# A routed convolution, attention and mixture-of-experts block: second layers in fp32, maxima in two halves, chores moved

**Trace summary.** How to read it: one execution, slowest core, us unless ns; L and a number is a source line. 1 busy time by engine, 2 the same in 40 slices (tenths; PEclk the granted TensorE clock), 3 DMA queues, 4 the chain that set the end, 5 groups by cost and what they waited for, 6 DMA issues and landing times.

```text
span 1484.9 us, 30140 instructions
## 1 busy us (share of the span) xinstructions
PE 1137.8 (77%) x11061; PEld 706.3 (48%) x11061; DVE 772.0 (52%) x2246; ACT 749.7 (50%) x1526; POOL 697.6 (47%) x709
## 2 busy tenths in 40 slices
PE   1173358865988788869897789878896989788978
PEld 1172254323743576347734574347634763452455
DVE  6355137524762476428752676248642864385153
ACT  0262340542556555755476555655575557523846
POOL 3454540530547454654456354735475544430357
PEclk9985586775889898978998898889898999886989
DMA  7474341136311822163314631272116330300000
GB/s 178 143 222 136 107 126 21 31 86 186 88 38 47 218 83 61 31 143 121 110 36 94 180 104 35 66 205 81 56 33 160 112 99 21 77 12 2 23 13 12
DMA packets 109744, 133.58 MB, mean 90 GB/s; under 512 B 63414, under 2 KB 71943, under 8 KB 109597
## 3 DMA queue, kind: packets, MB, share of 16 engines
q1 hardware_dynamic: 101405, 119.06, 29.7%
q0 software_dynamic: 8192, 12.60, 3.1%
HBM read 101.23 MB, written 29.98 MB: 88 GB/s over the span
## 4 chain that ended last, share of the span: by engine, by line
PE 34%; POOL 16%; DVE 15%; DMA 13%; issue 10%; SPq 4%; ACT 3%; DVEq 2%; POOLq 1%; ACTq 0%
PE ps_y L677 11%; PE ps_u L677 8%; PE ps_r L677 7%; POOL xs_dram L654 7%; DVE mpart L1292 7%; POOL ygot L641 6%; PE ps_m L677 5%; DMA qk_dram<-qk_hl 4%; PE ps_m L693 2%; DMA rsum_dram<-rsum 2%; DMA rb<-rsum_dram 2%; POOL hidl L665 2%; DVE xtok L1094 1%; DVE yt L1310 1%; SPq L489 1%
## 5 line engine op out<-in xcount | busy, mean ns | idle before, releaser
L665 POOL TENSOR_TENSOR hidl<-hid,hidh 128x512 f16<-128x512 f32 x336 | 386.8, 1166 | 501.5 <-ACT hidh L966 500.3
L965 ACT ACTIVATE hid<-ps_u 128x512 f32<-128x512 f32 x336 | 198.2, 590 | 266.8 <-PE ps_u L677 234.7
L1292 DVE TENSOR_REDUCE mpart<-ps_r 128x1 f32<-128x512 f32 (+2 forms) x576 | 285.2, 549 | 43.5 <-PE ps_r L677 30.7
L677 PE MATMUL ps_r<-ks,qs 96*128 96x512 f16 (+2 forms) x576 | 194.0, 383 | 120.4 <-DVE mpart L1292 70.9
L641 POOL DMA_INDIRECT ygot<-y_dram,slots x128 | 123.7, 967 | 162.0 <-DMA y_dram<-ysort 87.5
L966 ACT ACTIVATE hidh<-ps_u 128x512 f16<-128x512 f32 x336 | 197.6, 588 | 0.0
L989 ACT ACTIVATE probs<-ps_r 128x512 f32<-128x512 f32 (+3 forms) x352 | 152.3, 508 | 35.5 <-PE ps_r L677 35.4
L677 PE MATMUL ps_y<-probs,vaug 128*32 128x512 f32 (+3 forms) x1152 | 167.9, 517 | 1.8 <-ACT probs L989 1.8
L654 POOL DMA_INDIRECT xs_dram<-xtok,slots x128 | 131.8, 1030 | 49.1 <-issue 36.7
L677 PEld LDWEIGHTS ps_r<-ks,qs 96*128 96x128 f16 x576 | 59.2, 107 | 183.1 <-DVE mpart L1292 124.3
L677 PE MATMUL ps_u<-xch,w1c 97*128 97x512 f16 x384 | 133.4, 433 | 5.0 <-ACT hidh L966 3.8
(11 more groups left out here) (206 smaller groups left out, 2051.5 us busy)
## 6 DMA issues: line engine op xcount, KB each, us to landing
wring<-wq_dram SPq DMA_DIRECT2D x184, 336.0 KB, 3.6
y_dram<-ysort SPq DMA_DIRECT2D x40, 192.0 KB, 2.6
qk_dram<-qk_hl SPq DMA_DIRECT2D x32, 192.0 KB, 5.1
rb<-rsum_dram SPq DMA_DIRECT2D x24, 256.0 KB, 4.2
qs<-qk_dram SPq DMA_DIRECT2D x24, 192.0 KB, 4.8
ks<-qk_dram SPq DMA_DIRECT2D x24, 192.0 KB, 4.8
xtok<-in_x_dram SPq DMA_DIRECT2D x8, 384.0 KB, 5.3
out_dram<-xtok SPq DMA_DIRECT2D x8, 384.0 KB, 2.9
```

The costliest lines, as they stand in the source:

```text
L665: g.tensor_tensor(hidl[:, grp.k % 2, s.j, 0:w], hid[:, s.j, 0:w], hidh[:, grp.k % 2, s.j, 0:w], ALU.subtract).then_inc(hl_ready, 1)
L677: return nc.tensor.matmul(dst, lhsT, rhs, start=start, stop=stop, skip_group_check=True)
L965: a.activation(hid[:, j, 0:w], bank[:, 0:w], ACT.Gelu, scale=1.0 / WS)
L1292: v.tensor_reduce(mpart[:, h, i, part:part + 1], ps_r[k % 3][:, 0:w], AX, ALU.max).then_inc(mx_free, 1)
```

**Starting point.**

| of the profiled execution | value |
|---|---|
| its own time / its span | 1486.69 us / 1484.9 us |
| busy: PE, DVE, ACT, POOL | 1137.8, 772.0, 749.7, 697.6 us |
| mean granted clock of TensorE | 0.845 of full |
| chain that ended last, by engine | PE 34%, POOL 16%, DVE 15%, DMA 13%, issue 10% |
| low part of the hidden layer, POOL (L665) | 336 times, 386.8 us, 1166 ns each |
| second gelu, to f16, ACT (L966) | 336 times, 197.6 us, 588 ns each |
| gathers, POOL (L641) | 128 times, 123.7 us, 967 ns each |
| scatters, POOL (L654) | 128 times, 131.8 us, 1030 ns each |
| row maxima, DVE (L1292) | 576 times, 285.2 us, 549 ns each |
| weights of a block (DMA) | 184 transfers, 336.0 KB each |

**Reference program.**

```python
def conv(x):                                  # B,H,W,D = 8,32,32,96; E,HID,O = 8,384,96; TOP_K = 2
    logits = einsum('bhwd,de->bhwe', x, Wg) + bg
    gates = softmax(where(top-2 of logits, logits, -inf))
    h = gelu(einsum('bhwd,edf->bhwef', x, W1) + b1, approximate=False)
    y = einsum('bhwef,efo->bhweo', h, W2) + b2
    return einsum('bhweo,bhwe->bhwo', y, gates)

def attn(x):                                  # N_HEAD = 6, hd = 16, T = 1024
    q, k, v = split(x @ w_attn.T + b_attn)
    att = softmax(causal(q @ k.T / sqrt(hd)))
    return (att @ v) @ w_proj.T + b_proj

def ffn(x):                                   # 4 experts, HID = 384, TOP_K = 2
    probs = softmax(x @ gate_w + gate_b)
    masked = (probs of the top 2) / (their sum + 1e-9)
    h = gelu(einsum('bsd,edh->ebsh', x, w1) + b1, approximate=False)
    y = einsum('ebsh,ehd->ebsd', h, w2) + b2
    return einsum('bse,ebsd->bsd', masked, y)

x = x + conv(group_norm(x))
t = tokens(x)
t = t + attn(layer_norm(t))
t = t + ffn(layer_norm(t))
```

**Modification.** The second layers take the hidden layer and the weights in fp32: one bias matmul and three fp32 matmuls per block, no second gelu and no subtraction, and no split of W2 at the start. The weights of a block come in two transfers (W1's rows alone, W2 in fp32). The maxima are finished in two halves (heads 0 to 2, heads 3 to 5); those 20 of them that come last now lie in phase s, on two banks of their own, and the scores of phase s turn through three banks in place of five. The products q and k have banks of their own in place of the shared one. ScalarE issues the stores of the sorted results. Chores are moved to other slots: the normalisation and routing of the next image to earlier slots of phase a, the first scatter ahead of the gathers, the sums and their inverse later in phase c, the weight fetches one block at a time over phases s and c.

```diff
-MAX_C = 26
+MAX_C, MAX_A = 20, 52
...
-IN_S = [(0, "exp_c", 0, -2), *ROUTE, (2, "gather", 0, 0), (2, "gather", 1, 0),
-        (5, "route_c", 0, -2), (6, "route_c", 1, -2), (7, "route_c", 2, -2), (8, "route_c", 3, -2),
-        (10, "merge", 0, 0), (11, "ln1", 0, 0), (11, "scatter", 0, 1), (11, "scatter", 1, 1), (13, "ln1_apply", 0, 0),
-        (16, "merge", 1, 0), (16, "gate_a", 0, 1), (17, "ln1", 1, 0), (17, "scatter", 2, 1), (17, "scatter", 3, 1),
-        (19, "ln1_apply", 1, 0), (21, "x1_turn", 0, 0), (24, "x1_turn", 1, 0)]
-IN_C = [(0, "sums", 0, -1), (1, "qk", 0, 0), (2, "xs_load", 0, 1), (3, "qk", 1, 0), (5, "qk", 2, 0), (7, "qk", 3, 0),
-        (8, "sum_inverse", 0, -1), (9, "val", 0, 0), (11, "val", 1, 0),
-        *maxima_at(15, TC * GC - 1, 0, MAX_C, 0), *fetches(range(12, 28, 2)),
-        (14, "normalise_y", 0, -1), (15, "normalise_y", 1, -1),
-        *sorted_in(range(13, 31, 3), 1), (27, "project", 0, -1), (30, "project", 1, -1)]
+NORM = [(6, "x_turn", 0, 1), (8, "x_turn", 1, 1), (9, "gn_stats", 0, 1), (11, "gn_mean", 0, 1),
+        (13, "gn_spread", 0, 1), (15, "gn_apply", 0, 1), (17, "logits_a", 0, 1), (18, "route_a", 0, 1),
+        (19, "route_a", 1, 1), (20, "route_a", 2, 1), (22, "rank", 0, 1)]
...
+IN_S = [(0, "exp_c", 0, -2), (0, "exp_a", 0, 1), (0, "scatter", 0, 1), *maxima_at(0, 7, MAX_A, MAXU, -1),
+        (8, "maxima", 1, -1), (1, "gather", 0, 0), (1, "gather", 1, 0),
+        (2, "route_c", 0, -2), (9, "route_c", 1, -2), (9, "route_c", 2, -2), (10, "route_c", 3, -2),
+        (12, "merge", 0, 0), (13, "ln1", 0, 0), (14, "scatter", 1, 1), (16, "ln1_apply", 0, 0),
+        (19, "merge", 1, 0), (19, "ln1", 1, 0), (20, "scatter", 2, 1), (20, "scatter", 3, 1),
+        (23, "ln1_apply", 1, 0), (24, "x1_turn", 0, 0), *fetches(range(10, 26, 2))]
+IN_C = [(0, "x1_turn", 1, 0), (2, "xs_load", 0, 1), (2, "gate_a", 0, 1),
+        (2, "qk", 0, 0), (3, "qk", 1, 0), (4, "qk", 2, 0), (5, "qk", 3, 0), (6, "stack", 0, 0), (6, "stack", 1, 0),
+        (7, "val", 0, 0), (9, "val", 1, 0), (8, "sums", 0, -1), (10, "x_load", 0, 2), (13, "sum_inverse", 0, -1),
+        *maxima_at(15, TC * GC - 1, 0, MAX_C, 0), *fetches(range(14, 30, 2), 8),
+        (19, "normalise_y", 0, -1), (21, "normalise_y", 1, -1),
+        *sorted_in(range(11, 27, 3), 1), (28, "project", 0, -1), (31, "project", 1, -1)]
...
-        soft_banks = ps_r + ps_u
+        soft_banks = [ps_r[0]] + ps_u
...
                 mm(out, select[:], b2, True, False)
                 for j in range(HT):
-                    for part in range(2):
-                        mm(out, hidh[:, n % 2, j, tok], w2[:, j, part, :], False, False)
-                if i == 0:
-                    pe.wait_ge(hl_ready, HT * grp.k)
-                for j in range(HT):
-                    last = mm(out, hidl[:, n % 2, j, tok], w2[:, j, 0, :], False, j == HT - 1)
+                    last = mm(out, hid[:, n % 2, j, tok], w2[:, j, :], False, j == HT - 1)
...
-                a.activation(hid[:, j, 0:w], bank[:, 0:w], ACT.Gelu, scale=1.0 / WS)
-                a.activation(hidh[:, grp.k % 2, j, 0:w], bank[:, 0:w], ACT.Gelu, scale=1.0 / WS).then_inc(h_ready, 1)
+                a.activation(hid[:, grp.k % 2, j, 0:w], bank[:, 0:w], ACT.Gelu, scale=1.0 / WS).then_inc(h_ready, 1)
...
-                    if s.up and s.j < HT:
-                        w = P * len(QUADS[s.up.n]) if not s.up.moe else CH
-                        pool.wait_ge(h_ready, HT * grp.k + s.j + 1)
-                        g.tensor_tensor(hidl[:, grp.k % 2, s.j, 0:w], hid[:, s.j, 0:w], hidh[:, grp.k % 2, s.j, 0:w],
-                                        ALU.subtract).then_inc(hl_ready, 1)
...
-                sp.dma_start(wring[:, s, :], wq_dram[bass.ds(e, 1)].rearrange("a p f -> p (a f)")
+                sp.dma_start(wring[0:B2 + 2, s, 0:W1_COLS], w1q_dram[bass.ds(e, 1)].rearrange("a p f -> p (a f)")
+                             ).then_inc(w_in[s], 16)
+                sp.dma_start(wring[:, s, W1_COLS:].bitcast(F32), w2q_dram[bass.ds(e, 1)].rearrange("a p f -> p (a f)")
                              ).then_inc(w_in[s], 16)
```

More of the change, by code:

```diff
@@ L42 @@
 W1_COLS = 2 * HID
-W2_COLS = HT * 2 * D
+W2_COLS = HT * D * 2
 W_COLS = W1_COLS + W2_COLS
-XBUFS = 4
+XBUFS = 5
 YBUFS = 3
@@ L50 @@
 MAXU = len(MAX_UNITS)
+HALF_MAX = MAXU // 2
+MCOL = 32
 STEPS = len(SOFT_STEPS)
@@ L134, with fetches @@
-IN_C = [(0, "sums", 0, -1), (1, "qk", 0, 0), (2, "xs_load", 0, 1), (3, "qk", 1, 0), (5, "qk", 2, 0), (7, "qk", 3, 0),
-        (8, "sum_inverse", 0, -1), (9, "val", 0, 0), (11, "val", 1, 0),
-        *maxima_at(15, TC * GC - 1, 0, MAX_C, 0), *fetches(range(12, 28, 2)),
-        (14, "normalise_y", 0, -1), (15, "normalise_y", 1, -1),
-        *sorted_in(range(13, 31, 3), 1), (27, "project", 0, -1), (30, "project", 1, -1)]
+def fetches(slots, first=0):
+    return [(slot, "prefetch", first + n, 1) for n, slot in enumerate(slots)]
@@ new lines @@
+NORM = [(6, "x_turn", 0, 1), (8, "x_turn", 1, 1), (9, "gn_stats", 0, 1), (11, "gn_mean", 0, 1),
+        (13, "gn_spread", 0, 1), (15, "gn_apply", 0, 1), (17, "logits_a", 0, 1), (18, "route_a", 0, 1),
+        (19, "route_a", 1, 1), (20, "route_a", 2, 1), (22, "rank", 0, 1)]
+IN_A = [(6, "store", 0, -3), (1, "ln2", 0, -2), (2, "ln2", 1, -2),
+        (5, "ln2_apply", 0, -2), (7, "ln2_apply", 1, -2), (10, "x2_turn", 0, -2), (12, "x2_turn", 1, -2),
+        (15, "logits_c", 0, -2), *maxima_at(0, 13, MAX_C, HALF_MAX, -1), (14, "maxima", 0, -1),
+        *maxima_at(16, 27, HALF_MAX, MAX_A, -1), *NORM]
@@ L151, in schedule @@
         in_a = [(0, "x_load", 0, 1), (1, "load_w", 0, None),
[L152 to L154 removed]
+                (0, "split_w1", 0, None), *NORM]
+        in_s = [*((3, "scatter", n, 1) for n in range(4)), (3, "exp_a", 0, 1), (3, "ones", 0, None),
+                *((4 + n, "split_w1", 1 + n, None) for n in range(3)),
                 (10, "xs_load", 0, 1), (10, "x_load", 0, 2), (11, "keep_w", 0, None), (12, "consts", 0, None)]
[L156 removed]
+        in_c = [(0, "gate_a", 0, 1), *sorted_in(range(GA), 1), *fetches(range(2, 18))]
     if it == 0:
@@ L331, in build, with qk_bank, max_bank @@
         ps_m = ctx.enter_context(nc.psum_tensor("ps_m", [P, CH], F32))
-        soft_banks = ps_r + ps_u
+        soft_banks = [ps_r[0]] + ps_u
+        max_banks = [k % 3 if k < MAX_A else 1 + k % 2 for k in range(MAXU)]
+        max_before = [max((j for j in range(k) if max_banks[j] == max_banks[k]), default=-1) for k in range(MAXU)]
+        max_in_soft = max(k for k in range(MAXU) if max_banks[k] == 0)
         def soft_bank(k):
             return soft_banks[k % len(soft_banks)]
+        def qk_bank(k):
+            return ps_r[k % len(ps_r)]
+        def max_bank(k):
+            return ps_r[max_banks[k]]
         def ring(b, blk):
@@ L343, in build @@
         w1_loaded = [sem(f"w1_loaded{i}") for i in range(W_PARTS)]
-        w2_loaded = [sem(f"w2_loaded{i}") for i in range(W_PARTS)]
+        w2c_loaded = sem("w2c_loaded")
         watt_loaded, wproj_loaded = sem("watt_loaded"), sem("wproj_loaded")
@@ L373, in build @@
         hi_ready = sem("hi_ready")
-        qk_split, qk_out, qk_stacked, v_ready = sem("qk_split"), sem("qk_out"), sem("qk_stacked"), sem("v_ready")
-        mneg_ready, m_split, m_stacked = sem("mneg_ready"), sem("m_split"), sem("m_stacked")
+        qk_split, qk_stacked, v_ready = sem("qk_split"), sem("qk_stacked"), sem("v_ready")
+        qk_out = [sem(f"qk_out{i}") for i in range(2)]
+        qk_full, qk_free = sem("qk_full"), sem("qk_free")
+        mneg_ready, m_split = sem("mneg_ready"), sem("m_split")
+        m_stacked = [sem(f"m_stacked{i}") for i in range(2)]
         yt_ready, sums_in, rsum_ready = sem("yt_ready"), sem("sums_in"), sem("rsum_ready")
@@ L416, in load_weights @@
                     load_w1(part)
-                    load_w2(part)
+                for j in range(HT):
+                    sp.dma_start(w2q_dram[:, :, D * j:D * (j + 1)],
+                                 cW2[:, P * j:P * (j + 1), :]).then_inc(wq_out, 16)
                 sp.wait_ge(xs_zero, 1)
@@ L437, in keep_weights @@
                 sp.wait_ge(w1_ready, EA // 2)
-                sp.wait_ge(w2_ready, EA // 2)
-                sp.dma_start(wq_dram.rearrange("e p f -> p e f")[0:B2 + 1], wring[0:B2 + 1, 0:EA, :]
+                sp.dma_start(w1q_dram.rearrange("e p f -> p e f")[0:B2 + 1], wring[0:B2 + 1, 0:EA, 0:W1_COLS]
                              ).then_inc(wq_out, 16)
[L441 to L447, removed]
+                sp.dma_start(w1q_dram[:, B2 + 1:B2 + 2, D:].rearrange("e p f -> p e f"),
+                             wring[B2:B2 + 1, 0:EA, D:W1_COLS]).then_inc(wq_out, 16)
+                sp.dma_start(w1q_dram[:, B2 + 1:B2 + 2, 0:D].rearrange("e a f -> a e f"),
                              wring[B2:B2 + 1, 0:EA, HID:HID + D]).then_inc(wq_out, 16)
-                sp.wait_ge(wq_out, 80)
+                sp.wait_ge(wq_out, 16 * (HT + 3))
             def fetch(b, blk):
```

(82 more changed lines are left out.)

115 lines of the change are left out of this document (45 added, 70 removed).

**Forecast.** Waits between engines walking one order of slots were taken to set the time. Per image 28 - 15 = 13 us, 8 to 9 counted, about 68 us over eight images: 1425 us, range 1350 to 1505.

**Effect.** The edit cost 0.89% of the run time.

The changed kernel is slightly slower: 1508.03 us (median of 16 runs, 1490.19 to 1532.86) against 1487.17 us of the kernel before in the same comparison (16 runs, 1480.32 to 1495.46). The ratio is 1.0089, with an interval of 1.0058 to 1.0119. The ratio leaves out runs of either kernel that lie over 1.5% above its fastest, the medians do not; that is why the medians are further apart than the ratio. Two more executions of the changed kernel took 1492.99 us (the profiled one) and 1483.84 us.

A forecast was written before the change was run, and what follows sets the result against it.

The forecast's parts named there:

- The price of fp32: Second layers on TensorE: a block becomes 0.70 us, 0.27 more; about 15 us per image, 120 us in all, if unhidden.
- 6 us in phase a and 9 in c: Added TensorE time per image from 23 routed blocks in phase a and 32 dense blocks in phase c.
- 28 us per image taken away: Gains in phases s, c and a together; less 15 us leaves 13 per image, of which 8 to 9 counted.
- 8 us from phase s: Phase s: without the subtraction nothing in c waits for GpSimd's scatters; softmax can end in about 44 us, 8 less.
- 12 from c: Start of phase c: VectorE's wait for the row sums' round trip shortened by using the inverse five slots later; 12 us.
- 8 from a: Phase a: 20 fewer maxima and one gelu per tile give some 8 us per image.
- The 44 us that the prediction set as the goal for s: Phase s: softmax, with 38 us of ScalarE and 46 of TensorE, can end in about 44 us.
- a per-image balance: Whole program: 28 - 15 = 13 us per image, 8 to 9 counted, over eight images about 68 us.
- The rival named in the prediction: TensorE nearly full: fp32 lands whole, only phase s gains; 7 us per image lost, about 1545 us; slower 0.14.
- Its condition on the clock: Part of the slower case: TensorE's clock falls below the 0.80 of phase c.

**Why the prediction was wrong.**

The prediction was 1425 us (1350 to 1505), faster with a chance of 0.80. The measured time is 1508 us, 0.9% slower.

**The main cause of the outcome.** Each block of 128 tokens costs TensorE 0.75 us in three fp32 matmuls where nine f16 matmuls and the bias took 0.43, and TensorE, busy 77% of the span before, had too few idle gaps to hide it: it went from 34% of the chain that ended last to 59%. With nine 16-bit matmuls per block in their place (bf16, at lower precision) and everything else as changed, the kernel takes 1383.03 us: the fp32 matmuls cost 125 us, 8% of the time, and that is more than the 108 us that all the rest gained (1491.05 to 1383.03). Of these 108 us, 55 are what dropping the second gelu and GpSimd's subtraction brought back. As whole parts the same holds: fp32 second layers alone in the old kernel take 1556.35 us (4.3% slower, with the relief of ScalarE and GpSimd already in it); the new slots, banks and stores alone, with the old second layers, take 1438.46 us (3.4% faster). The product of the two is the measured result within its interval.

**The price of fp32 was right in its sum, in part by luck.** The prediction read 0.22 us per fp32 matmul from the projection, 0.70 us per block and 120 us in all. Measured: 0.75 us per block, and 125 us. Where it falls was not foreseen: per image the forecast had 6 us in phase a and 9 in c, the profiles have 6.2 and 4.3, and the stretch after the last scores, which holds 64 of the 440 blocks, pays 31 us. The Trainium skill, in "FP8 and Floating Point Precision", section "TensorE Precision Notes", says that a true fp32 matmul takes four passes through the array. By that alone, an estimate, a block would be 0.04 + 3 x 4 x 0.043 = 0.56 us; the trace has 0.75, so this estimate does not give it. The Trainium skill's "TensorE: Matmul & The Clock Gate", section "Weight-path perf modes — Fast Weight Load (FWL) and DoubleRow", says that the fast load of a 128-column stationary operand is not used for fp32. The trace agrees in direction: the shortest loads of the fp32 hidden layer take 187 and 190 ns, those of the f16 bias operand beside them 95 and 96 ns. No run here separates the load from the passes.

**The step that failed: 28 us per image taken away.** The prediction had 8 us from phase s, 12 from c and 8 from a, and counted about 23.5 of the 28, or 188 us in eight images. With the 16-bit matmuls, that is with TensorE's load per block as before, the phases a, s and c measured 41.0, 49.5 and 55.4 us against 48.7, 44.0 and 66.5 in the kernel before: 7.7 us from a, 11.1 from c, and minus 5.5 from s, together 13.3 us per image, and the whole kernel gained 108 us and not 188. The terms for a and c were good in size; the term for s was wrong in sign. It put the 20 row maxima that came into s at nothing, while the term for a took their leaving as a gain. With the maxima out of s again and five score banks in place of three, s took 39.8 us and not 49.0, a 7.4 us more and c 1.1 more. So moving them, with the banks, cost s 9.2 us and gave a and c 8.5: nearly all of a's 7.7 us is work that s then had to do. (The prediction also has 20 fewer maxima in a; the edit takes 14 out of a and 6 out of c.)

**Why phase s was misread.** The prediction took a stretch of 52 us for phase s, saw GpSimd's gathers and scatters fill it to its end at 797.6 us in the chain of waits, and concluded that they bound it. But the windows were even cuts of time, not phases. TensorE's last scores were over and the dense experts under way at 789.7 us; the phase took 43.7 us. The scatters ran on beneath phase c, and what they held up there (low parts at 797.6 us) belongs to c's term, where it was in part counted already. What dropping the low parts and the second gelu gave back in c is 3.3 us per image (58.7 us with them, 55.4 without). The 44 us that the prediction set as the goal for s were the old length already; with the maxima taken out and five banks the phase took 39.8 us, so the rest of the change was worth 4.2 us there and not 8.

**The end of the program.** The prediction multiplied a per-image balance by eight. But fp32's price and its relief don't fall in the same places. After the last image's scores there are still 64 blocks of dense experts and few waits for the relief to shorten (5.5 us, from 85.1 to 79.6, at 16-bit matmuls): in the profiles this stretch went from 85.3 to 110.7 us. With 16-bit matmuls in those 64 blocks alone, it took 80.3 us and the kernel 1474.46 us, 1.3% faster than before. In the profiled execution of 1492.99 us the changed kernel was 19.0 us ahead when the stretch began and lost 25.4 us in it. The lead is not the same in every execution: one of 1547.28 us began the stretch 25.6 us behind the kernel before, after long times at half clock.

**The rival named in the prediction** was the right mechanism with the wrong detail. It had the fp32 matmuls land on a nearly full TensorE, and "only phase s gives its 8 us back", 1545 us. In fact s gave nothing, and a and c gave about what was foreseen. Its condition on the clock, that phase c would fall below 0.80, did not come: in the image shown, c was granted 0.94 of full after and 0.82 before. The clock cost time in the last stretch instead, and in the execution of 1547.28 us also in the dense phase before the last scores, where it was 0.67.

**What stays open**: how the 25.4 us at the end split. The kernel without maxima in s has the same 659 matmuls there and was back at full clock sooner; its last stretch took 97.1 us. So 13.6 us of the 110.7 go with the clock, and 17.4 us separate 97.1 from the stretch with 16-bit matmuls (97.09 and 79.65), near the 64 x 0.32 = 20.5 us that the matmuls cost at full clock; this compares one profile of each. Open too is the 1.7% (by the ratios) between the changed kernel and the one without maxima in s, which the same two profiles lay on the clock in the last stretch but do not settle. That moving the row sums' inverse gave c its gain was argued from the chain of waits and not run by itself.

**What to carry to other kernels.**

Before trading several 16-bit matmuls for fewer fp32 ones, price both on TensorE from records of the same width in the same trace: here 9 x 0.043 us against 3 x 0.236, so that taking 389 us of work from GpSimd and 147 us from ScalarE cost 125 us of real time on TensorE and brought back 55. A chore that is moved must be charged to the phase that takes it as well as credited to the one that loses it. Relief on engines that are not the last to finish must be found again as a shorter wait of the one that is; relief and price should be summed phase by phase, the phases cut where the busiest engine changes its work and not at even times, and the fill and the tail of the pipeline summed by themselves.

**What the runs showed of the hardware that was not expected.**

TensorE can stay at half clock while it is busy without a break. In the last stretch, after a pause, the three kernels with 16-bit second layers (bf16, the kernel before, and the changed one with the old second layers) were back at full clock within 20 us; here the bf16 one:

```profile
1330.00:1340.00 10.00, 2.15 (x8) 1.28 (x8) 6.66 (x26) 1.92 (x3) 2.38 (x4) 0.67 0.14 40
1340.00:1350.00 10.00, 9.38 (x54) 4.05 (x55) 4.63 (x40) 4.94 (x8) 0.00 (x0) 0.50 0.00 0
1350.00:1360.00 10.00, 10.00 (x135) 7.26 (x134) 2.88 (x12) 4.43 (x8) 0.00 (x0) 0.97 0.01 2
```

With fp32 second layers the clock stayed at 0.50 for over 30 us in the changed kernel, for 50 us in the old one with fp32 alone (fully busy in 40 of them), and for less than 10 us in the one without maxima in s, which has the same instructions there as the changed one; from the old kernel with fp32 alone:

```profile
1500.00:1510.00 10.00, 10.00 (x39) 7.23 (x38) 1.01 (x5) 2.19 (x4) 0.00 (x0) 0.50 0.01 2
...
1530.00:1540.00 10.00, 10.00 (x42) 7.48 (x42) 0.99 (x4) 2.19 (x4) 0.00 (x0) 0.53 0.00 0
```

In none of the three 16-bit profiles are two such 10 us slices in a row fully busy at half clock; an execution of the changed kernel of 1547.28 us has stretches of 50, nearly 40 and 50 us. It differs from one execution to the next of the same program: the changed kernel's times spread over 43 us in one comparison (1490.19 to 1532.86) and over 63 with all its executions (1483.84 to 1547.28), those of the bf16 kernel over 5 us (1379.39 to 1384.66), of the kernel before over 15. With fp32 second layers this kernel was slower and also less steady. What decides when the clock comes back was not tried.
